# A three-layer graph network: products of eight node tiles after the edge phase, and six edge tiles turned among node products

**Profile.** How to read it: one execution, slowest core, us unless ns; L and a number is a source line. 1 busy time by engine, 2 the same in 40 slices (tenths; PEclk the granted TensorE clock), 3 DMA queues, 4 the chain that set the end, 5 groups by cost and what they waited for, 6 DMA issues and landing times.

```text
span 1625.1 us, 21640 instructions
## 1 busy us (share of the span) xinstructions
PE 1539.5 (95%) x7518; PEld 1254.6 (77%) x7518; DVE 970.7 (60%) x2158; ACT 723.2 (44%) x1366; POOL 549.0 (34%) x513
## 2 busy tenths in 40 slices
PE   5999999899999599999989999969999999899996
PEld 4787888688888488888868888847888887788885
DVE  6877776556555276766655565526666674555552
ACT  5667544233322376666522333227566662233221
POOL 4655331444432200100043443223354345344323
PEclk9999999999999799999999999988999999999999
DMA  9776664455543677777554454359899996355434
GB/s 323 249 250 216 224 230 176 149 113 89 91 65 46 149 245 252 242 246 243 198 162 105 86 90 71 46 116 336 284 340 325 318 309 202 71 89 91 78 46 52
DMA packets 148299, 284.92 MB, mean 175 GB/s; under 512 B 18200, under 2 KB 18240, under 8 KB 148192
## 3 DMA queue, kind: packets, MB, share of 16 engines
q1 hardware_dynamic: 121312, 220.61, 39.9%
q0 software_dynamic: 26880, 62.93, 22.1%
HBM read 126.69 MB, written 156.78 MB: 174 GB/s over the span
## 4 chain that ended last, share of the span: by engine, by line
PE 89%; DVE 3%; DMA 3%; ACT 2%; POOL 1%; issue 1%; POOLq 0%; SPq 0%; ACTq 0%
PE bank L586 13%; PE bank L584 13%; PE bank L585 13%; PE bank L684 6%; PE bank L685 6%; PE bank L686 6%; PE bank L570 6%; PE bank L705 6%; PE bank L704 6%; PE bank L703 6%; PE bank L669 3%; DMA node_z<-rows_out,into_i 2%; DVE h_pre L1094 1%; DMA out<-rows_out,into_i 1%; PE bank L612 1%
## 5 line engine op out<-in xcount | busy, mean ns | idle before, releaser
L584 PE MATMUL bank<-w_high_r,xt_low 128*128 128x512 f32 x948 | 397.8, 420 | 0.0
L586 PE MATMUL bank<-w_high_r,xt_high 128*128 128x512 f32 x948 | 378.4, 399 | 0.0
L585 PE MATMUL bank<-w_low_r,xt_high 128*128 128x512 f32 x948 | 378.0, 399 | 0.0
L808 ACT ACTIVATE h_high<-h_pre 128x500 fp32r<-128x500 f32 x120 | 74.7, 622 | 481.8 <-DVE h_pre L1094 481.8
L473 POOL DMA_INDIRECT rows_in<-node_x,sorted_src x120 | 123.2, 1026 | 424.5 <-PE bank L669 249.6
L586 PEld LDWEIGHTS bank<-w_high_r,xt_high 128*128 128x128 f32 x948 | 180.7, 191 | 42.6
L684 PE MATMUL bank<-xt_low,w_high_p 128*128 128x500 f32 x480 | 198.8, 414 | 13.5 <-DVE xt_low L1077 9.0
L898 DVE TENSOR_TENSOR xt_low<-bank,xt_high 128x512 fp32r<-128x512 f32 x158 | 109.3, 692 | 168.0 <-ACT xt_high L770 167.5
L585 PEld LDWEIGHTS bank<-w_low_r,xt_high 128*128 128x128 f32 x948 | 181.6, 192 | 32.7
L584 PEld LDWEIGHTS bank<-w_high_r,xt_low 128*128 128x128 f32 x948 | 181.4, 191 | 32.5
L570 PE MATMUL bank<-ident,xn 128*128 128x128 f32 x948 | 147.1, 279 | 48.5 <-ACT xn L790 42.5
(11 more groups left out here) (123 smaller groups left out, 2164.2 us busy)
## 6 DMA issues: line engine op xcount, KB each, us to landing
node_x<-xn SPq DMA_DIRECT2D x237, 256.0 KB, 2.8
node_z<-rows_out SPq DMA_DIRECT2D x158, 256.0 KB, 2.1
rows_in<-node_z SPq DMA_DIRECT2D x158, 256.0 KB, 4.1
out<-rows_out SPq DMA_DIRECT2D x79, 256.0 KB, 3.1
rows_in<-x SPq DMA_DIRECT2D x78, 256.0 KB, 3.0
residual<-x SPq DMA_DIRECT2D x78, 256.0 KB, 4.0
stage<-Wr_t SPq DMA_DIRECT2D x12, 256.0 KB, 3.9
stage<-Wp_t SPq DMA_DIRECT2D x3, 1024.0 KB, 7.9
```

Source lines behind the costliest of these rows:

```text
L584: nc.tensor.matmul(psum, low[:, k, :], w_high["r"][:, k, :], start=(k == 0), stop=False)
L585: nc.tensor.matmul(psum, high[:, k, :], w_low["r"][:, k, :], start=False, stop=False)
L586: last = nc.tensor.matmul(psum, high[:, k, :], w_high["r"][:, k, :], start=False, stop=(k == K - 1))
```

**Starting point.**

| what | us |
|---|---|
| median of 3 runs | 1625.74 (1623.15 to 1631.23) |
| profiled execution: its own time | 1626.87 |
| profiled execution: its span | 1625.1 |
| PE busy in the span | 1539.5 (95%) |
| DVE busy | 970.7 (60%) |
| ACT busy | 723.2 (44%) |
| POOL busy | 549.0 (34%) |

**Computes.**

```python
def _sage_conv(x, src, dst, Wp, bp, Wl, bl, Wr):
    h = jax.nn.relu(x @ Wp.T + bp)
    agg = jax.ops.segment_sum(h[src], dst, num_segments=N)
    cnt = jax.ops.segment_sum(jnp.ones((src.shape[0],), x.dtype), dst, num_segments=N)
    agg = agg / jnp.maximum(cnt, 1.0)[:, None]
    return agg @ Wl.T + bl + x @ Wr.T
...
h = jnp.maximum(_layernorm(x, axis=-1), 0.0)
...
x = _sage_conv(x, src, dst, Wp0, bp0, Wl0, bl0, Wr0)
x = _relu_ln(x, g0, be0)
x = _sage_conv(x, src, dst, Wp1, bp1, Wl1, bl1, Wr1)
x = _relu_ln(x, g1, be1)
x = _sage_conv(x, src, dst, Wp2, bp2, Wl2, bl2, Wr2)
...
x = x + ...
```

**Modification.** In the first two layers only 71 tiles (`product_count`) are turned and multiplied in the node phase. The last eight tiles (`late`) are only normalised and stored there, each beside every eighth product, and their rows of `node_z` receive the bias alone. At the end of the edge phase the eight are loaded back from `node_x` and turned, two per edge tile; their products run after the last edge product, ahead of the next layer's first node products, and are copied to `held`, which POOL adds when the next layer has loaded these rows. To keep `Wr` until then, the three weight matrices change places from layer to layer, and the next `Wr` is split at step 36 of the edge phase in place of 12. The third layer has no late tiles. In all layers six edge tiles are turned among the last three node products, two after each; before, it was two tiles, one after each of the last two. The tiles 6 and 7 are turned after the first projection, where before each of the four projections was followed by a turn.

```diff
-EDGE_TURNS_AT = 2
+EDGE_TURNS_AT = 3
+LATE = 8
+LATE_AT = 4
+LATE_OUT_AT = (-8, -6, -4, -2, 0)
+LATE_TURNS = 2
...
-STEP_SPLIT_R = 12
+STEP_SPLIT_R = 36
...
+        late_count = [LATE] * (LAYERS - 1) + [0]
+        product_count = [NODE_TILES - c for c in late_count]
...
+            for n in range(product_count[l]):
+                order.append(n)
+                j, rest = divmod(n - LATE_AT, 8)
+                if rest == 0 and 0 <= j < late_count[l]:
+                    order.append(product_count[l] + j)
...
+        def w_home(m, l):
+            return ("rpl".index(m) + l) % 3
...
+        def edge_turns(l, i):
+
+            first = 2 * (i - (product_count[l] - EDGE_TURNS_AT))
+            return range(first, first + 2) if 0 <= first < 2 * EDGE_TURNS_AT else []
+
+        def late_turns(l, s):
+
+            first = LATE_TURNS * (s - (EDGE_TILES - GROUP))
+            return range(first, first + LATE_TURNS) if first >= 0 and late_count[l] else []
...
                     all_added(sp, EDGE_TILES * l)
-                    for t in range(IN_RING):
-                        load_node(l, t)
+                    sp.wait_ge(turned, late_no_of(l - 1, LATE - 1) + 1)
+                    for u in range(IN_RING):
+                        load_node(l, u)
...
+                        if t >= product_count[l]:
...
+                            sp.dma_start(node_z[t * P:(t + 1) * P, :], bias_z[:]).then_inc(base_stored, DMA)
...
+                        sp.dma_start(rows_in[:, j, :], node_x[t * P:(t + 1) * P, :]).then_inc(late_loaded[j], DMA)
...
+            def add_late(l, u):
+
+                slot, j = u % IN_RING, late_no(tile_of[l][u])
+                pool.wait_ge(n_loaded[slot], node_dma(l, u, IN_RING))
+                pool.wait_ge(late_out_done, LATE * (l - 1) + j + 1)
+                G.tensor_tensor(rows_in[:, slot, :], rows_in[:, slot, :], held[:, j, :], ALU.add
+                                ).then_inc(late_added, 1)
...
+            def turn(rows, c):
+
+                if c >= 2:
+                    pe.wait_ge(xt_low_done, c - 1)
+                for k in range(K):
+                    last = nc.tensor.transpose(bank[c % 2][:, k * P:(k + 1) * P], rows[:, k * P:(k + 1) * P], ident[:])
+                last.then_inc(turned, 1)
...
+            def late_turn(l, j):
+                pe.wait_ge(late_loaded[j], DMA * (l + 1))
+                turn(rows_in[:, j, :], late_no_of(l, j))
+
+            def late_product(l, j):
+                pe.wait_ge(xt_low_done, late_no_of(l, j) + 1)
...
             for l in range(LAYERS):
-                for i in NODE_STEPS:
-                    if is_node(i + AHEAD_TURN):
+                for i in node_steps(l):
+                    if is_product(l, i + AHEAD_TURN):
                         node_turn(l, i + AHEAD_TURN)
-                    if is_node(i):
+                    if l and 0 <= i + LATE < LATE:
+                        late_product(l - 1, i + LATE)
+                    if is_product(l, i):
                         node_product(l, i)
...
-                    if 0 <= i - (NODE_TILES - EDGE_TURNS_AT) < EDGE_TURNS_AT:
-                        edge_turn(l, i - (NODE_TILES - EDGE_TURNS_AT))
-
-                for t in range(EDGE_TURNS_AT, GROUP):
-                    edge_turn(l, t)
+                    for t in edge_turns(l, i):
+                        edge_turn(l, t)
+
                 for m in range(GROUP):
                     project(l, 0, m)
-                    edge_turn(l, GROUP + m)
+                    if m == 0:
+                        for t in range(2 * EDGE_TURNS_AT, 2 * GROUP):
+                            edge_turn(l, t)
                 for s in range(EDGE_TILES):
                     g, i = s // GROUP, s % GROUP
                     if s + 2 * GROUP < EDGE_TILES:
                         edge_turn(l, s + 2 * GROUP)
+                    for j in late_turns(l, s):
+                        late_turn(l, j)
                     if g + 1 < GROUPS:
                         project(l, g + 1, i)
                     edge_product(l, s)
...
+            def late_out(l, j):
+                dve.wait_ge(late_product_done, LATE * l + j + 1)
                 if l:
-                    dve.wait_ge(n_relu, (l - 1) * NODE_TILES + t + 1)
+                    dve.wait_ge(late_added, LATE * l)
+                V.tensor_copy(held[:, j, :], bank[4 + j % 4][:]).then_inc(late_out_done, 1)
...
                 for m in range(GROUP):
                     h_pre_of(l, 0, m)
+                    if m == 0:
+                        for t in range(2 * EDGE_TURNS_AT, 2 * GROUP):
+                            edge_xt_low(l, t)
                     h_sum_of(l, 0, m)
                     h_low_of(l, 0, m)
-                    edge_xt_low(l, GROUP + m)
```

More of the change, by code:

```diff
@@ L76, in sage_kernel @@
     assert GROUP_ROWS % 2 == 0 and XT_RING * K * P <= K * GROUP_ROWS
-    assert out.shape[0] == TABLE_ROWS
+    assert out.shape[0] == TABLE_ROWS and LATE == IN_RING and LATE_TURNS * GROUP == LATE
     with ExitStack() as ctx:
@@ L96, in sage_kernel @@
         stage = sb("stage", [P, K, D], F32)
-        w_high = {m: sb(f"w_high_{m}", [P, K, D], F32R) for m in "plr"}
-        w_low = {m: sb(f"w_low_{m}", [P, K, D], F32R) for m in "plr"}
+        w_high_home = [sb(f"w_high{i}", [P, K, D], F32R) for i in range(3)]
+        w_low_home = [sb(f"w_low{i}", [P, K, D], F32R) for i in range(3)]
         bias_z = sb("bias_z", [P, D], F32)
@@ L242, in sage_kernel @@
         n_xn_stored = sems("n_xn_stored", XN_RING)
-        n_turned = sem("n_turned")
-        n_xt_high = sem("n_xt_high")
-        n_xt_low = sem("n_xt_low")
+        turned = sem("turned")
+        xt_high_done = sem("xt_high_done")
+        xt_low_done = sem("xt_low_done")
         n_product = sem("n_product")
@@ L271, in uses, with units_at, late_no, products_until @@
             return -(-(count - slot) // ring)
-        def node_dma(l, t, ring):
-            return DMA * (l * uses(NODE_TILES, ring, t % ring) + turns(t, ring))
+        late_count = [LATE] * (LAYERS - 1) + [0]
+        product_count = [NODE_TILES - c for c in late_count]
+        tile_of = []
+        for l in range(LAYERS):
+            order = []
+            for n in range(product_count[l]):
[3 more added lines that the diff above has]
+                    order.append(product_count[l] + j)
+            tile_of.append(order)
+        unit_of = [{t: u for u, t in enumerate(order)} for order in tile_of]
+        assert all(len(order) == NODE_TILES for order in tile_of)
+        def units_at(l, n):
+            if not 0 <= n < product_count[l]:
+                return []
+            u = unit_of[l][n]
+            return [u] + ([u + 1] if u + 1 < NODE_TILES and tile_of[l][u + 1] >= product_count[l] else [])
+        def late_no(t):
+            return t - product_count[0] if t >= product_count[0] else None
+        def products_until(l):
+            return sum(product_count[:l])
+        def turned_until(l):
+            return sum(product_count[i] + EDGE_TILES + late_count[i] for i in range(l))
+        def node_no(l, n):
+            return turned_until(l) + n
+        def edge_no_of(l, t):
+            return turned_until(l) + product_count[l] + t
+        def late_no_of(l, j):
+            return turned_until(l) + product_count[l] + EDGE_TILES + j
+        def node_dma(l, u, ring):
+            return DMA * (l * uses(NODE_TILES, ring, u % ring) + turns(u, ring))
+        def stored_until(l, slot):
+            return DMA * (sum(uses(product_count[i], OUT_RING, slot) for i in range(l)) + (2 if slot == 0 else 0))
         def edge_dma(l, t, ring):
@@ L290, in all_z_stored, with is_product, w_high, w_low @@
             for s in range(OUT_RING):
[L291 to L299, removed]
+                eng.wait_ge(n_stored[s], stored_until(l + 1, s))
+            if late_count[l]:
+                eng.wait_ge(base_stored, DMA * LATE * (l + 1))
+        def is_product(l, n):
+            return 0 <= n < product_count[l]
+        def w_home(m, l):
+            return ("rpl".index(m) + l) % 3
+        def w_high(m, l):
+            return w_high_home[w_home(m, l)]
+        def w_low(m, l):
+            return w_low_home[w_home(m, l)]
+        def by_chunk(buf, s):
+            return buf[:, s * K * P:(s + 1) * K * P]
+        def flat(buf, a):
+            return buf[:, a].rearrange("p k c -> p (k c)")
+        def node_xt(high, t):
+            return by_chunk(flat(h_high if high else h_low, 1), t % XT_RING)
+        def late_xt(high, j):
+            xt, h = (xt_high, h_high) if high else (xt_low, h_low)
+            return by_chunk([xt[0][:], xt[1][:], flat(h, 0)][j // XT_RING], j % XT_RING)
         def edge_xt(buf, t):
@@ L375, in _ @@
                     t = i + 3
-                    if l == LAYERS - 1 and is_node(t):
+                    if l == LAYERS - 1 and is_product(l, t):
                         slot = t % RES_RING
@@ L417, in _ @@
```

(160 more changed lines are left out.)

183 lines of the change are left out of this document (93 added, 90 removed).

**Outcome.** The kernel now needs 3.6% less time.

The kernel after took 1568.51 us (median of 4 runs, 1567.50 to 1569.72), the kernel before 1624.45 us beside it. The ratio is 0.9639, with a 95% interval of 0.9619 to 0.9659: 59 us less, 55 to 62 by the interval (the two medians differ by 56 us). The profiled execution of the kernel after took 1569.72 us, with a span of 1568.0 us, 57.1 us under the span before.

What follows compares the result with a forecast made beforehand. PE was taken to bound the kernel. Savings of 32 (gaps) + 10 + 2 (edge phases' starts) + 4 (slow-clock matmuls) = 48 us, with 3 us left for new waits, gave 1581 us, range 1567 to 1599.

Steps and rivals of the forecast that it cites:

- slow matmuls behind the gaps: On PE after the gaps, steadier work was to spare matmuls at the slow clock, an estimated 4 us.
- 3 us held back for new waits: Over the whole kernel, 3 us of the 48 us summed saving were left for new waits.
- the forecast's idle terms: PE idle to be saved: 32 us in the two gaps between layers, 10 and 2 us at edge phases' starts.
- PE bounds the kernel, and idle time is what the change can take: PE is busy for all 259 us of the second layer's node phase; no PE work is removed, products fill gaps.
- Eight products outlast the chain to the first normalised tile: Between layers, eight late products take 22 us against 19 us remaining; both gaps fall to about 1 us, saving 32 us.
- Edge phases' starts at 2.5 us of idle in two layers, and 3 to 4 us of wait for the gather in the third: Idle of 7.4 us falls to 2.5, saving 5 us in each of two layers; 2 us saved in the third.
- the way to a slower kernel: Each of 16 extra normalised tiles holds PE 3.2 us, 51 us in all, about 1635 us; chance 0.04 slower by over 0.5%.

**Why the prediction was right in its mechanism and too small in its sum.**

The forecast was 1581 us, 45 us less than before, in a range of 1567 to 1599 us. The kernel took 1568.5 us, 57 us less by the spans of the profiled executions, 56 by the medians and 59 by the ratio of the runs. The time came out on the lower edge of the range (0.9639 x 1624.45 = 1565.8 us is just below it): the sum was 11 to 14 us too small. By the spans it was 12 us, and two terms make them up. Of PE's busy time the forecast counted only slow matmuls behind the gaps, 4 us; it fell by 12.9 us, some 5 to 6 of them at the lower clock behind the gaps and some 7 that the sum put at nothing. And 3 us held back for new waits were not needed.

The main cause: the eight late products run in the time in which PE waited between two layers for the last scattered adds to land, be loaded back and be normalised. With the late tiles alone the kernel took 1585.7 us (ratio 0.9741, 0.9713 to 0.9768), 41.4 us of the 57.1 by spans. PE's wait on the first normalised tile (14.5 us in the first gap) vanished, and the chain it waited for was as long as before, 18 us there and 19 us after. It is products that count, not a busy PE: 60 thrown-away matmuls in the same gap of the kernel before left the time as it was (ratio 1.0003). And their number counts: with four late tiles the kernel took 1591.4 us, by spans half-way between none and eight, with 9.8 us of wait left in the first gap.

The second cause, six edge tiles turned among the last node products, was worth 15.8 us by spans when it was the only change (1606.0 us, ratio 0.9857, that is 18 to 28 us). By spans both parts add up to the whole, 57.2 against 57.1 us; by the ratios they come to 65 against 59 us, so a remainder of a few us is not excluded.

Point by point:

- **PE bounds the kernel, and idle time is what the change can take: right.** Idle time of PE fell by 44.2 us; the forecast's idle terms were 32 for the gaps and 12 for the edge phases' starts, 44 us. That the two agree to 0.2 us is partly luck: the gaps gave 33.7 us, the edge phases' starts 11.6, the kernel's first 26 us had 1.4 us more, and 0.3 us came at its end.
- **Eight products outlast the chain to the first normalised tile: right, and closer than was reckoned.** The forecast set 22 us of products against 19 us of chain. In the order of the kernel only six late products stand ahead of the first turn, with the bias product 20.2 us against 19.0, and the tile was ready 1.2 us before PE came to turn it. No gap had a wait left, where 1 us each was put in.
- **Edge phases' starts at 2.5 us of idle in two layers, and 3 to 4 us of wait for the gather in the third: right.** The trace shows 2.46 us of wait for `h_low`, the low part that the scan's split makes, and 4.1 us in two waits for the gather.
- **The term that was mis-sized: "Steadier work also spares slow-clock matmuls after the gaps, an estimated 4 us", for which no working was given.** PE's busy time fell by 12.9 us. In the first gap alone the work from the bias product to the end of the first node product came down by 20.5 us, of which 16.6 us were waits (14.49 + 0.29 + 1.78); the other 4 us were busy time. The kernel before with every hole of the gaps filled by thrown-away matmuls shows the lower clock's share: 2.9 us in the first gap and 2.0 in the second by the traces, 5.9 us (3.9 to 8.0) for both by the ratio of the runs. The first node product then took 2.9 us where it had taken 4.9.
- **What is left of the 12.9 us, some 7 us, was in no term, and its cause stays open.** By parts, the early turns alone took 3.6 us off PE's busy time and the late tiles alone 9.3. A turn that is followed by a wait is recorded with 0.60 to 0.66 us, while one that is followed by work gives PE up after 0.36 us, and the list of PE's waits has 25 before and 9 after; that fits, but it is argued, not shown.
- **The 3 us held back for new waits: not needed.** The waits that the change brought, 4.1 us for the gather and 2.46 us in each edge phase for `h_low`, were in the sum already; only the 1.4 us at the kernel's start were not.
- **Extra tiles normalised beside products hold PE up (the way to a slower kernel): did not happen.** Tiles go on at 3.23 us from turn to turn, as in the kernel before, and PE is busy for all 195 us from 575 to 770 us of the kernel after.

How the lower clock is charged can be had from the Trainium skill too, and for this gap its figure is too dear. The Trainium skill, page "TensorE: Matmul & The Clock Gate", section "Terms", puts the penalty at the throttled time times one less the ratio of pulses passed; for 20.5 us at a granted clock of 0.5 that would be an estimated 10.2 us. The runs do not agree: 2.9 us were measured in the first gap. For 20.48 - 7.50 = 13.0 us of that stretch PE had nothing to run, as the view of windows of the kernel before shows (columns: span, length, PE busy and count, granted clock, DMA share, GB/s):

```profile
552.16:572.64 20.48, 7.50 (x23) 0.50 0.86 292
```

The measurement decides: count the matmuls that run at the lower clock, not the time at it.

**What to carry to other kernels.**

Where an engine that bounds the kernel waits at a phase's joint for a chain of other work, look for work of the phase before that nothing needs until later, and hold back as much of it as the chain is long: here 19.0 us against a bias product and six late products, 20.2 us, with 1.2 us to spare, while two more late products filled the holes behind the first two turns. When such a gap is priced, take the time from the last useful instruction ahead of it to the first useful one that runs at its usual rate behind it, and subtract the work's usual time; in the first gap idle time alone gave 16.6 of 20.5 us. Keeping the engine busy with nothing is worth only the slow instructions behind the gap, 2.9 us here, and small holes left open undid even that.

**What the runs showed of the hardware.**

Small holes were enough for the lower clock: with the gap filled to 563.4 us, rests of 1.02, 0.76 and 2.24 us around three turns let the granted clock fall to 0.5, that is from 2.4 to 1.2 GHz (0.60 and 0.54 as means of the 4 us that it fell and rose in). With those holes filled too it stayed at 1.00. The view of windows of the kernel with the holes open, PE alone, columns as above:

```profile
562.00:566.00 4.00, 2.22 (x12) 1.00 1.01 362
566.00:570.00 4.00, 1.76 (x9) 0.60 1.05 398
570.00:574.00 4.00, 4.00 (x11) 0.54 0.86 317
```

It fell without any idle time too. In the kernel before, 32 matmuls of one column (the third layer's `shift` through `Wp`) ran back to back, and the clock came down to 0.5 in their course, from 1152.9 to 1159.7 us; behind the same 32 matmuls of the second layer, at 618 us, it stayed at 1.00. The timeline of PE and, last, the row of windows:

```profile
1150.53 4.68 PE L648 MATMUL bank<-shift,stage 128*128 128x1 f32 x32
...
1157.23 0.63 PE L584 MATMUL bank<-w_high_r,xt_low 128*128 128x512 f32 x1
1157.66 0.63 PE L585 MATMUL bank<-w_low_r,xt_high 128*128 128x512 f32 x1
...
1152.90:1159.70 6.80, 6.80 (x25) 0.50 0.35 124
```

The product behind them ran at 0.43 us from one matmul to the next, against 0.23 us at full clock. The Trainium skill, page "TensorE: Matmul & The Clock Gate", section "Part 1: The HAM clock gate", gives 426.7 ns and 215.7 ns for 512 columns at the two levels, measured on back-to-back matmuls there: the first agrees with this trace, and the second is less than the 0.233 us that these products take.
